# Expert 0's first layer in two halves within the last batch's attention, and a new order of the steps of all engines, in a decoder block with soft mixture of experts

## The chip, the cores and the metric

The kernel runs on all 8 cores of one Trainium2 chip. Each core computes 4 of the 32 sequences and exchanges nothing with the others. The metric is device time in microseconds (us) of the slowest core. Engines are called as in the profile: PE (TensorE), DVE (VectorE), ACT (ScalarE), POOL (GpSimd), SP (SyncE, which issues most DMAs).

## The reference

One pre-norm decoder block on x (32 sequences of 100 tokens, D=256), with a context of 361 keys a sequence:

```
x = x + self_attention(layernorm(x))            # causal, 16 heads of 16, rope
x = x + cross_attention(layernorm(x), ctx)      # 16 heads, 361 keys, biases
xn = rmsnorm-like normalisation of x, times gamma
logits = xn @ slot_embeds^T                     # 100 tokens x (8 experts x 128 slots), a sequence
dispatch = softmax over the tokens              # each slot mixes the tokens of its sequence
combine  = softmax over all 1024 slots          # each token mixes all slots
slots = dispatch^T @ xn
out_e = gelu(slots_e @ w1[e] + b1[e]) @ w2[e] + b2[e]      # hidden 1024, e = 0..7
x = x + combine @ out
```

All is float32. A product of two float32 matrices is computed in three passes (high parts by high parts, and each high part by the other's low part), so every operand is split: ACT rounds it ("round", the high part), DVE or POOL subtracts that from the whole ("leave", the low part).

## The kernel before

**Two blocks.** `attention_and_routing` does everything up to expert 0's dispatch weights for the core's four batches (0 to 3), then all engines meet at the end of the block, and `experts` runs the eight experts one after the other over all four batches (512 slot columns an expert: 4 batches by 128 slots).

**Order in the first block.** It is a software pipeline written out by hand. A call of `stages` on each engine takes lists of (step, lag, place): the lag says in which turn relative to the batch a step runs, and the place, from the strings `sa`, `cx`, `xa`, `rt`, where in the turn. The resulting program order of an engine is fixed; engines wait for each other by semaphores. A *turn* of cross attention does two things at once: for batch b+1 the scores of 16 heads (`c_scores`, L758) with their row maxima on DVE (`c_find_max`, L1045), and for batch b twelve units of transposed scores (`c_scores_t`, L771, "st0" to "st11"), their exponentials on ACT (L1271, the tile eT) and the product with the values (`c_weigh_values`, L785, "pv0" to "pv11").

**Between two turns** there is a chain. The 16 maxima are transposed by PE (`c_transpose_max`, L743), DVE makes the shifts from them (`c_make_shift`, L1051, tile t_sin), SP's DMA writes them into the rows of the queries (`place_shift`, qm_hi<-t_sin, L508), and only then may PE start st0 of the batch. The batch that has had its pv11 goes on to `c_copy_o_raw` (ACT), `c_transpose_back`, `c_divide`, `c_transpose_o`, `c_project_out` (L549), `c_add_to_x` (DVE), then to routing: `route_moments` (variance, L1103), `route_root` (ACT, L65 and L67), `normalise` (xn_tokens, L1109), `transpose_xn` (L830), `round_xnT`, `leave_xnT` (L1115), `first_logits`, `first_max`, `first_exp`, `invert_first_sum` and `first_transpose` (L848): the logits and dispatch weights of expert 0.

**Other work laid into the turns.** The slots' embeddings are transposed, rounded and left in four parts (`transpose_slots` L819, `round_slots` L1326, `leave_slots` L1093), one in each of four turns; after them `token_logits(b)` multiplies a batch's tokens with all slots (L86, four matmuls of 512 columns) and `find_max(b)` takes the row maximum over 1024 slots (L93). Before, all four token products lie behind the last batch's chain. Expert 0's w1 arrives by a 1 MB DMA (`load_w1`, w_raw) after the last `place_shift`, and ACT rounds it (`round_w1`, L1295) in the tail.

**The second block, before.** For expert 0: `fill_slots` (L1592, slots = dispatch by tokens, eight matmuls for each half of D), `round_slots` and `leave_slots` (L1808, L1701), `spread_nmax`; DVE also subtracts w1's low part (`leave_w1`, L1724) and splits w2 (L1717, L1719). Then for each expert e: `logits(e+1)` (L1574), `layer_1` (L1611: 8 hidden chunks of 6 matmuls of 512 columns), gelu twice on ACT (L1817, L1818: h, and h_hi rounded), `split_h` on DVE (L1709), `layer_2` (L1626: for each batch 24 matmuls of 256 columns), the next expert's dispatch (`exp_dispatch` L1788, `transpose_dispatch` L1582, `fill_slots(e+1)`) and `combine_batch` (L1642). The bias on the second layer's result is `add_bias` (L1733), its split runs on POOL (L1857, L1859), the sum into the result is `add_to_y` (L1737). For the next expert ACT rounds w1 (`round_w`, L1822) and DVE leaves its low part.

## Time and profile before

| | us |
|---|---|
| three timed runs: median (lowest to highest) | 429.68 (429.4 to 429.9) |
| the profiled execution's own time | 431.55 |
| its span on the slowest core (core 5), first to last instruction | 428.2 |
| spans of the eight cores | 420.9 to 428.2 |
| PE busy in the span | 377.8 (88%) |
| DVE, ACT, POOL busy | 267.5, 221.6, 124.1 |
| start of the last batch's first transposed scores (core 5) | 175.08 |
| the barrier between the blocks (core 5) | 202.15 |

The profile shows one execution on the slowest core. All times further down are microseconds from its first instruction. The trace names a group by line, engine, output tile and input tile; in brackets behind it stands the idle time of the engine ahead of it and what ended that. PEclk is the granted clock of TensorE: 1.00 is 2.4 GHz and 0.50 is 1.2 GHz, and a value in between is a mean over a stretch that has both.

### The profile page before, as it was taken

The numbers are of one execution on the slowest core, as the hardware profiler recorded it, in microseconds if no ns is written. First come the engines' busy times: TensorE is split into PE (matmuls) and PEld (weight loads), VectorE is DVE, ScalarE is ACT, GpSimd is POOL, SyncE is SP. The second block draws the span as 40 slices with busy tenths as digits, with TensorE's granted clock in tenths as the row PEclk, the third lists the DMA queues.
The fourth block names the chain that finished last, engine by engine and source line by source line (L and its number), as shares of the span: only waits on it lengthen the run. The fifth ranks groups of instructions, "written<-read, shape, count | busy, mean of one in ns | idle before, by whom it ended". The sixth has DMA issues, their size and how long they took to land.

```text
span 428.2 us, 7263 instructions; the slowest of 8 cores (420.9 to 428.2 us)
## 1 busy us (share of the span) xinstructions
PE 377.8 (88%) x2692; PEld 325.5 (76%) x2692; DVE 267.5 (62%) x513; ACT 221.6 (52%) x410; POOL 124.1 (29%) x160
## 2 busy tenths in 40 slices
PE   3657988978797887796999999999999999999995
PEld 1546767855575665664989899898998989989894
DVE  4726466476556755257666866668667675676734
ACT  3404444654243534352593773947838468385650
POOL 8913314255212200000006143061340613406430
PEclk9968999979568879796699999999999999999998
DMA  7866436332430200020323303233032221330001
GB/s 162 208 151 107 118 92 194 80 109 58 94 98 10 59 11 0 12 100 0 110 99 98 102 11 110 100 99 71 41 111 100 70 70 70 107 105 2 2 0 38
DMA packets 17979, 34.02 MB, mean 79 GB/s; under 512 B 8144, under 2 KB 12472, under 8 KB 15768
## 3 DMA queue, kind: packets, MB, share of 16 engines
q1 hardware_dynamic: 17432, 32.74, 28.0%
q0 software_dynamic: 512, 0.82, 0.8%
q8 instruction: 21, 0.34, 0.3%
q14 instruction: 14, 0.11, 0.1%
HBM read 23.63 MB, written 0.41 MB: 56 GB/s over the span
## 4 chain that ended last, share of the span: by engine, by line
PE 52%; DVE 1%; issue 0%
PE ex_p_e L1626 21%; PE ex_p_h L1611 21%; PE ex_p_c L1642 3%; PE ex_p_l L1574 2%; PE ex_p_x L1592 2%; PE ex_p_l L1592 2%; PE ex_p_l L1582 1%; PE ex_p_c L1562 0%; DVE ex_y L1737 0%; PE ex_p_c L1636 0%; DVE x_all L1744 0%; DVE ex_eo L1733 0%; DVE ex_inv L1742 0%
## 5 line engine op out<-in xcount | busy, mean ns | idle before, releaser
L1611 PE MATMUL ex_p_h<-ex_slots_hi,w_store 128*128 128x512 f32 x256 | 80.1, 395 | 0.0
L1626 PE MATMUL ex_p_e<-ex_w_hi,ex_h_hi 128*128 128x256 f32 x256 | 72.4, 283 | 0.0
L1626 PE MATMUL ex_p_e<-ex_w_hi,ex_h_lo 128*128 128x256 f32 x256 | 71.9, 281 | 0.0
L1626 PE MATMUL ex_p_e<-ex_w_lo,ex_h_hi 128*128 128x256 f32 x256 | 71.8, 281 | 0.0
L1709 DVE TENSOR_TENSOR ex_h_lo<-ex_h,ex_h_hi 128x512 fp32r<-128x512 f32 x64 | 43.3, 697 | 22.1 <-ACT ex_h_hi L1818 22.1
L1611 PEld LDWEIGHTS ex_p_h<-ex_slots_hi,w_store 128*128 128x128 f32 x256 | 47.8, 189 | 9.3
L1817 ACT ACTIVATE ex_h<-ex_p_h,b 128x512 f32<-128x512 f32 x64 | 44.2, 690 | 20.0 <-PE ex_p_h L1611 14.9
L1611 PE MATMUL ex_p_h<-ex_slots_lo,w_store 128*128 128x512 f32 x128 | 50.0, 390 | 0.0
L1626 PEld LDWEIGHTS ex_p_e<-ex_w_hi,ex_h_hi 128*128 128x128 f32 x256 | 48.3, 189 | 0.4
L1626 PEld LDWEIGHTS ex_p_e<-ex_w_hi,ex_h_lo 128*128 128x128 f32 x256 | 48.2, 188 | 0.3
L1626 PEld LDWEIGHTS ex_p_e<-ex_w_lo,ex_h_hi 128*128 128x128 f32 x256 | 48.3, 189 | 0.0
L1818 ACT ACTIVATE ex_h_hi<-ex_p_h,b 128x512 fp32r<-128x512 f32 x64 | 43.6, 681 | 0.0
L1045 DVE TENSOR_REDUCE k_rot<-p_s 100x1 f32<-100x361 f32 x64 | 32.5, 527 | 14.1 <-PE p_s L758 10.0
L1848 POOL CAST ex_combine_hi<-ex_combine 128x400 fp32r<-128x400 f32 x8 | 4.1, 516 | 113.9 <-ACT ex_combine L1802 113.9
L1271 ACT ACTIVATE eT<-p_e 120x400 f32<-120x400 f32 (+1 forms) x48 | 23.1, 503 | 27.0 <-PE p_e L771 26.7
L1857 POOL CAST ex_eo_hi<-ex_eo 128x258 fp32r<-128x258 f32 x30 | 27.7, 922 | 26.5 <-DVE ex_eo L1733 26.5
L1733 DVE TENSOR_TENSOR ex_eo<-ex_p_e,b 128x256 f32<-128x256 f32 x32 | 13.6, 425 | 30.3 <-PE ex_p_e L1626 29.9
L1611 PEld LDWEIGHTS ex_p_h<-ex_slots_lo,w_store 128*128 128x128 f32 x128 | 24.2, 189 | 5.6
L1859 POOL TENSOR_TENSOR ex_eo_lo<-ex_eo,ex_eo_hi 128x258 fp32r<-128x258 f32 x30 | 24.1, 803 | 2.4
L785 PE MATMUL p_o<-eT,c_v 120*32 120x100 f32 (+1 forms) x384 | 19.0, 307 | 4.7 <-ACT eT L1271 4.5
L1724 DVE TENSOR_TENSOR w_store<-w_raw,w_store 128x2048 fp32r<-128x2048 f32 x8 | 21.6, 2706 | 0.0
L1808 ACT ACTIVATE ex_slots_hi<-ex_p_x,gamma_col 128x512 fp32r<-128x512 f32 x8 | 5.5, 688 | 27.7 <-PE ex_p_x L1592 27.7
(281 smaller groups left out, 826.7 us busy)
## 6 DMA issues: line engine op xcount, KB each, us to landing
w_raw<-in_ffn_w_dram SPq DMA_DIRECT2D x16, 1024.0 KB, 5.1
qm_hi<-c_q_hi SPq DMA_DIRECT2D x32, 50.0 KB, 2.0
shared<-in_ctx_t_dram SPq DMA_DIRECT2D x4, 362.0 KB, 4.6
k_store<-c_k_hi SPq DMA_DIRECT2D x16, 90.5 KB, 2.1
b<-in_ffn_b_dram SPq DMA_DIRECT2D x8, 128.0 KB, 4.4
w_raw<-in_ffn_slots_dram SPq DMA_DIRECT2D x1, 1024.0 KB, 5.4
qm_hi<-s_q_hi SPq DMA_DIRECT2D x16, 50.0 KB, 2.9
qm_lo<-s_q_lo SPq DMA_DIRECT2D x16, 50.0 KB, 2.4
```

The source lines that it names most:

```text
L785: mm = pe.matmul(p_o[V2 * a:V2 * a + V2, t * S:(t + 1) * S], c_v[0:KEYS[n], b, n, VW * h:VW * h + V2], eT[0:KEYS[n], u % ER, a, :], start= ...
L1045: dve.tensor_reduce(c_nmax[:, h:h + 1], p_s[h % 2][0:S, 0:SC], X, ALU.max, negate=True).then_inc(c_max_ready, 1)
L1271: act.activation(eT[0:nk, u % ER].rearrange("k h q -> k (h q)"), p_e[u % 2][0:nk, 0:HP * S], ACT.Exp).then_inc(c_e_ready, 1)
L1592: mm = pe.matmul(to[:, b * P:(b + 1) * P], xn_tokens[:, b, c * P:(c + 1) * P], dispatchT[:, b, :], start=True, stop=True)
L1611: mm = pe.matmul(p_h[m % 3][:, 0:R], w[:, c, cols], a[:, c, :], start=n == 0, stop=n == 3 * DC - 1)
L1626: mm = pe.matmul(p_e[b % 2][:, 0:D], a[:, m, rows], w[:, m, :], start=m == 0 and n == 0, stop=m == HC - 1 and n == 2)
L1709: dve.tensor_tensor(h_lo[:, m, :], h[:, (HC * e + m) % 3, :], h_hi[:, m, :].bitcast(F32), ALU.subtract).then_inc(h_split, 1)
L1724: dve.tensor_tensor(first["w1_lo"][:], w1_raw[:].rearrange("p a b -> p (a b)"), first["w1_hi"][:].bitcast(F32), ALU.subtract).then_inc(w1_ ...
L1817: act.activation(h[:, (HC * e + m) % 3, :], p_h[m % 3][:, 0:R], ACT.Gelu, bias=b1[:, e, m:m + 1]).then_inc(h_ready, 1)
L1818: act.activation(h_hi[:, m, :], p_h[m % 3][:, 0:R], ACT.Gelu, bias=b1[:, e, m:m + 1]).then_inc(h_ready, 1)
L1857: pool.tensor_copy(eo_hi[:, b, :], eo[:, b, :]).then_inc(eo_split, 1)
L1859: pool.tensor_tensor(eo_lo[:, b, :], eo[:, b, :], eo_hi[:, b, :].bitcast(F32), ALU.subtract).then_inc(eo_split, 1)
```

## The change

**1. Expert 0's first layer in halves.** One half of expert 0's 512 slot columns (batches 0 and 1) is made while batch 3 is in its chain. New on PE: `fill_early(0)`, `fill_early(1)` (the slots of batches 0 and 1), six `half_layer(m)` of six matmuls of 256 columns each (hidden chunks 0 to 5), and `fill_early(2)`; on ACT `round_early`, on DVE `leave_early`. Behind the barrier are left `fill_last` (3 matmuls), the other half of chunks 0 to 5 and the whole of chunks 6 and 7 (`layer_1_first`). The banks of PSUM and the tiles of the slots are now shared by the two blocks.

**2. Weights of expert 0 split earlier.** w1's load moves on SP from behind the last `place_shift` to ahead of `place_shift(2)`; ACT rounds w2 in batch 1's turn and w1 in batch 2's turn (four quarters each), POOL leaves w2's low part in eight pieces in batch 2's turn, DVE leaves w1's in four quarters in batch 3's turn.

**3. Expert 0 and the step to expert 1, reordered.** `logits(1)` first; then the first layer's rest, `layer_2(0, b)` for all four batches in one go, and behind them `transpose_dispatch(1)`, two `combine_batch`, `fill_slots(1)`, one more `combine_batch` and `logits(2)` (before, these lay between the four batches of `layer_2`). Experts 1 to 7 stay as they were.

**4. Routing and slots.** The slots' embeddings are transposed two parts a turn, in batch 0's and 1's turns; `token_logits(0)` and `(1)` move into batch 3's turn; the row maximum over slots is taken in two halves (those of batches 2 and 3 as two instructions at separate places) and joined behind the barrier.

**5. Small reorderings within the turns**, on all engines; the two that the rows below show are `c_make_shift` on DVE and `route_root` on ACT.

The core of the diff:

```diff
-        sa = places("v q max k back st0 xn o pv0 st1 mx0 pv1 qk st2 mx1 out st3 mx2 pv2 pv3 mx3")
+        sa = places("v q max k back st0 st1 o pv0 xn mx0 pv1 out qk st2 mx1 st3 mx2 pv2 pv3 mx3")
-        rt = places("xn _ _ _ dispatch _ _ moments scale _ _")
+        rt = places("xn _ _ _ dispatch _ _ _ moments scale _")
...
-                    (CROSS, [(c_place_q, -1, xa["qT"]), (place_shift, 1, xa["max"]), (only(B - 1, load_w1), 1, xa["slots"])])], *STEPS)
+                    (CROSS, [(c_place_q, -1, xa["qT"]), (place_shift, 1, xa["max"]), (only(1, load_w1), 1, xa["slots"])])], *STEPS)
...
+            def fill_early(b):
+                pe.wait_ge(firstT_ready, b + 1)
+                if b < 2:
+                    pe.wait_ge(c_shift_ready, B)
+                else:
+                    pe.wait_ge(slots_left, DC)
...
+            def half_layer(m):
+                if m == 0:
+                    pe.wait_ge(slots_left, DC)
+                    pe.wait_ge(w_left, W_XO + PARTS)
+                    pe.wait_ge(max_ready, 2)
...
+                three_passes(to, [(w_of(w, c), a[:, c, 0:2 * P]) for c in range(DC) for w, a in (
+                    (w1_hi, slots_hi), (w1_lo, slots_hi), (w1_hi, slots_lo))])
...
+            def leave_w1(i):
+                dve.wait_ge(w_rounded, W_2 + PARTS + i)
...
+                dve.tensor_tensor(w1_lo[:, cols], stage_1f[:, cols], w1_hi[:, cols].bitcast(F32), ALU.subtract).then_inc(w_left, 1)
...
-            cross_part = [(c_make_shift, 1, xa["max"]), (leave_slots, 1, xa["slots"]), (c_divide, 2, xa["back"]),
+            cross_part = [(c_make_shift, 1, xa["max"] - 0.026), (in_pair(leave_slots, 0), 1, xa["early_slots"]), (in_pair(leave_slots, 1), 1, xa["slots"] + 0.1),
+                          (c_divide, 2, xa["back"]),
...
+            def leave_w2(i):
+                pool.tensor_tensor(first["w2_lo"][:, cols], stage_2f[:, cols], first["w2_hi"][:, cols].bitcast(F32), ALU.subtract)
...
-            fill_slots(0, 0)
-            fill_slots(0, 1)
+            fill_last(0)
+            fill_last(1)
+            logits(1)
+            layer_1_first(0)
+            layer_1_first(1)
             spread_nmax()
-            for e in range(E):
+            for m in range(2, HC):
+                layer_1_first(m)
+            for b in range(B):
+                layer_2(0, b)
+            transpose_dispatch(1)
+            combine_batch(0, 0)
+            combine_batch(0, 1)
+            fill_slots(1, 0)
+            fill_slots(1, 1)
+            combine_batch(0, 2)
+            for e in range(1, E):
```

**How rows move, place 1: DVE at the end of the turn in which batch 3's maxima are taken** (k_rot is the row maximum of a head, t_sin the shift of batch 3, snT_lo a part of the slots, route_store the low part of batch 2's xnT). Before, with the waits of each row:

```order
L1109 TENSOR_SCALAR xn_tokens<-x_all,mv,norm_term 100x256 [waits scale_refined]
L1093 TENSOR_TENSOR snT_lo<-p_x,snT_hi 128x512 [waits snT_rounded]
L1045 TENSOR_REDUCE k_rot<-p_s 100x1 [waits c_s_made] x3
L1115 TENSOR_TENSOR route_store<-p_q,route_store 128x2x100 [waits xnT_rounded]
L1051 TENSOR_TENSOR t_sin<-p_x,kinds 16x200 [waits c_q_hi_placed0,c_maxT_made]
```

The same place of the change:

```order
L1155 TENSOR_SCALAR xn_tokens<-x_all,mv,norm_term 100x256 [waits scale_refined]
L1091 TENSOR_REDUCE k_rot<-p_s_y 100x1 [waits c_s_made]
L1097 TENSOR_TENSOR t_sin<-p_x,kinds 16x200 [waits c_q_hi_placed0,c_maxT_made]
L1161 TENSOR_TENSOR route_store<-p_q_c,route_store 128x2x100 [waits xnT_rounded]
```

The shift stands ahead of route_store, and the slots' part and two of the three maxima queued behind it are gone from this place. In the three turns before, two maxima of the next batch stand directly ahead of the shift both before and after the change, and the first of them waits for the transposed maxima (c_maxT_made).

**Place 2: ACT in batch 2's turn** (eT are the exponentials of units, norm_term the root of the routing). Before:

```order
L1354 COPY shared<-p_q 100x128 [waits firstT_made,k_rotated,q_rotated]
L1271 ACTIVATE eT<-p_e 121x400 [waits c_pv_unit,c_sT_made]
L65 ACTIVATE norm_term<-var 100x1 [waits squares_ready]
L67 ACTIVATE norm_term<-norm_term 100x1 [waits scale_rooted]
L1271 ACTIVATE eT<-p_e 120x400 [waits c_pv_unit,c_sT_made] x2
L1326 CAST snT_hi<-p_x 128x512 [waits snT_made]
```

The same place of the change (w_store is w1's high part, in quarters):

```order
L1366 CAST w_store<-w_raw 128x512 [waits c_sT_made,c_v_made,w1_in]
L1341 ACTIVATE eT<-p_e_h 121x400 [waits c_pv_unit,c_sT_made]
L1441 COPY shared<-p_q_c 100x128 [waits firstT_made,k_rotated,q_rotated]
L1341 ACTIVATE eT<-p_e_h 120x400 [waits c_pv_unit,c_sT_made]
L1366 CAST w_store<-w_raw 128x512 [waits c_sT_made,c_v_made,w1_in]
L1341 ACTIVATE eT<-p_e_h 120x400 [waits c_pv_unit,c_sT_made]
L65 ACTIVATE norm_term<-var 100x1 [waits squares_ready]
L67 ACTIVATE norm_term<-norm_term 100x1 [waits scale_rooted]
L1341 ACTIVATE eT<-p_e_h 121x400 [waits c_pv_unit,c_sT_made]
```

The root stands behind two more exponentials than before, with quarters of w1 between them.

**Place 3: PE in the last batch's chain** (w_store and kT_store hold the weights of expert 0 and the slots; p_t the projections). Before, from the transposes of batch 3's result on:

```order
L549 MATMUL p_t<-xw_o_lo,oT_hi 100x256 
L848 MATMUL p_q<-ident,shared 100x128 [waits first_exps,first_softmax]
L86 MATMUL p_e<-snT_hi,route_store 100x512 [waits snT_rounded,xnT_rounded,c_e_ready,c_max_ready]
L86 MATMUL p_e<-snT_hi,route_store 100x512 x3
L86 MATMUL p_s<-snT_hi,route_store 100x512 [waits xnT_rounded,snT_rounded,max_ready]
L86 MATMUL p_s<-snT_hi,route_store 100x512 x3
L830 MATMUL p_q<-ident,xn_tokens 128x100 [waits firstT_ready,xn_ready]
```

The change, from pv11 of the last batch on:

```order
L556 MATMUL p_s_y<-kT_store,w_store 128x256 [waits max_ready,w_left,slots_left]
L556 MATMUL p_s_y<-kT_store,w_store 128x256 x5
L804 MATMUL p_t_l<-ident,o_raw 100x128 [waits c_x_added,c_o_raw_ready]
L804 MATMUL p_t_l<-ident,o_raw 100x128 x3
...
L556 MATMUL p_s_y<-kT_store,w_store 128x256 x6
L810 MATMUL p_t_l<-ident,o 128x100 [waits c_divided]
L810 MATMUL p_t_l<-ident,o 128x100
L556 MATMUL p_s_y<-kT_store,w_store 128x256 x6
```

Three half layers stand within the chain of pv11, transposes and projection; the first waits for three things (the slots' low part, w1's low part, the row maxima of batches 0 and 1).

## Rows read from the trace of the kernel before

**Rows 1.** Chain of waits that ended last: start us, us, what

```profile
202.19 2.05 PE ex_p_x L1592 x8
...
221.33 5.70 PE ex_p_e L1626 x48
...
230.67 0.89 PE ex_p_x L1592 x8
```

**Rows 2.** Windows: from:to, length, busy PE PEld DVE ACT POOL, PEclk, DMA share, GB/s

```profile
134.60:155.30 20.70, 17.13 (x169) 13.48 (x169) 13.56 (x38) 8.88 (x23) 2.78 (x5) 0.84 0.15 35
...
175.10:188.40 13.30, 11.87 (x134) 8.61 (x134) 3.14 (x11) 7.24 (x18) 0.00 (x0) 0.74 0.18 59
188.40:202.15 13.75, 9.53 (x44) 6.56 (x44) 10.03 (x25) 4.49 (x14) 0.00 (x1) 0.80 0.06 23
202.15:235.99 33.84, 33.80 (x204) 31.49 (x205) 21.85 (x30) 19.57 (x28) 9.08 (x10) 0.88 0.30 98
235.99:263.14 27.15, 27.15 (x183) 25.14 (x183) 18.74 (x28) 17.44 (x25) 8.25 (x10) 1.00 0.28 83
```

**Rows 3.** Windows again, cut where the granted clock changes

```profile
176.40:183.10 6.70, 6.70 (x67) 5.23 (x66) 1.40 (x5) 2.77 (x7) 0.00 (x0) 0.51 0.01 2
183.10:196.80 13.70, 10.26 (x97) 6.77 (x96) 8.29 (x25) 7.30 (x19) 0.00 (x0) 0.99 0.22 78
196.80:210.30 13.50, 11.64 (x43) 10.29 (x44) 7.62 (x13) 3.98 (x8) 2.00 (x2) 0.50 0.27 87
```

**Rows 4.** Waits from 100 to 202: us in total, times, longest us

```profile
PE p_e L771 <- DMA qm_hi<-t_sin: 5.5, 4, 1.8
...
PE p_o L785 <- ACT eT L1271: 4.5, 7, 1.6
```

**Rows 5.** Timeline of DVE at three ends of turns: start us, us, line

```profile
130.50 0.97 DVE L1045 TENSOR_REDUCE k_rot<-p_s 100x1 f32<-100x361 f32 x2 [0.71 <-PE p_x L743]
...
151.44 0.35 DVE L1115 TENSOR_TENSOR route_store<-p_q,route_store 128x200 fp32r<-128x200 f32 x1
...
171.60 0.37 DVE L1115 TENSOR_TENSOR route_store<-p_q,route_store 128x200 fp32r<-128x200 f32 x1 [1.42 <-ACT route_store L1332]
```

**Rows 6.** Timeline of PE: batch 3's transposed maxima

```profile
170.93 0.25 PE L743 MATMUL p_x<-ident,k_rot 100*128 100x100 f32 x1
```

**Rows 7.** DMA issues: the shifts (150 to 180), the weights (page)

```profile
qm_hi<-t_sin SPq DMA_DIRECT2D x2, 100.0 KB, 2.8
...
w_raw<-in_ffn_w_dram SPq DMA_DIRECT2D x16, 1024.0 KB, 5.1
```

**Rows 8.** Timeline of ACT: the root, and a cast of 512 columns

```profile
144.04 0.20 ACT L65 ACTIVATE norm_term<-var 100x1 f32<-100x1 f32 x1 [1.87 <-DVE var L1103]
...
146.21 0.59 ACT L1326 CAST snT_hi<-p_x 128x512 fp32r<-128x512 f32 x1 [0.94 <-PE p_x L819]
```

**Rows 9.** Timeline of PE: pv7 in the same turn

```profile
144.93 0.38 PE L785 MATMUL p_o<-eT,c_v 120*32 120x100 f32 x8 [1.39 <-ACT eT L1271]
```

**Rows 10.** Timeline of PE in the tail

```profile
195.88 0.39 PE L830 MATMUL p_q<-ident,xn_tokens 100*128 100x100 f32 x2 [1.86 <-DVE xn_tokens L1109]
```

**Rows 11.** Timeline of ACT in expert 0: a gelu, table, rounding of w1

```profile
212.97 0.69 ACT L1817 ACTIVATE ex_h<-ex_p_h,b 128x512 f32<-128x512 f32 x1
...
222.65 1.28 ACT L1788 ACT_TABLE_LOAD   x1
...
224.81 1.90 ACT L1822 CAST w_store<-w_raw 128x2048 fp32r<-128x2048 f32 x1
```

**Rows 12.** Timeline of DVE in expert 0: w1's low part

```profile
202.25 2.29 DVE L1724 TENSOR_TENSOR w_store<-w_raw,w_store 128x2048 fp32r<-128x2048 f32 x1
...
227.40 2.76 DVE L1724 TENSOR_TENSOR w_store<-w_raw,w_store 128x2048 fp32r<-128x2048 f32 x1
```

**Rows 13.** Timeline of POOL in expert 0

```profile
227.27 0.74 POOL L1859 TENSOR_TENSOR ex_eo_lo<-ex_eo,ex_eo_hi 128x258 fp32r<-128x258 f32 x1
227.96 2.46 POOL L1857 CAST ex_eo_hi<-ex_eo 128x258 fp32r<-128x258 f32 x1
```

More of the change, by code:

```diff
@@ L135, in attention_and_routing @@
         t_cos = first["shared"][2]
-        w_o_hi = sb("w_o_hi", [P, DC, D], F32R)
-        w_o_lo = sb("w_o_lo", [P, DC, D], F32R)
+        w_o_hi, w_o_lo, xw_v_hi, xw_v_lo = (part(first["w2_hi"], DC * D * i, D) for i in range(4))
+        slots_hi, slots_lo = first["slots_hi"], first["slots_lo"]
         kept_logits, dispatch, dispatchT = expert_rows(first["shared"])
@@ L375, in attention_and_routing @@
         firstT_ready = sem("firstT_ready")
+        slots_made, slots_rounded, slots_left = (first[n] for n in ("slots_made", "slots_rounded", "slots_left"))
         block = ctx.enter_context(nc.Block())
@@ L421, in only, with in_pair @@
             return lambda b: stage(*which) if b == batch else None
+        def in_pair(stage, which):
+            return lambda b: stage(2 * b + which) if 2 * b < QUADS else None
         def after_first(stage):
@@ L1150, in _ @@
                           (invert_first_sum, 0, xa["o"] + 0.002)]
-            route_part += [(only(turn, find_max, b), 0, place) for b, (_, (turn, place)) in enumerate(FILLING)]
+            cross_part += [(only(B - 1, find_max, 0), 1, xa["pv1"] + 0.002), (only(B - 1, find_max, 1), 1, xa["pv7"] + 0.115),
+                           (only(B - 1, leave_early), 1, xa["st11"] + 0.003), (only(B - 1, find_half_max, 2, 0), 2, rt["moments"] + 0.01),
+                           (only(B - 1, find_half_max, 2, 1), 2, rt["scale"] + 0.01)]
+            cross_part += [(only(B - 1, leave_w1, i), 1, xa[f"st{3 * i}"] + 0.001) for i in range(PARTS)]
+            route_part += [(only(B - 1, find_half_max, B - 1, 0), 0, xa["back"] + 0.002),
+                           (only(B - 1, find_half_max, B - 1, 1), 0, xa["o"] + 0.016)]
             stages([(0, self_part), (CONTEXT, context_part), (CROSS, cross_part), (ROUTE, route_part)], *STEPS)
@@ L1515, in experts @@
         c_ready = sem("c_ready")
[L1516 to L1518 removed]
+        slots_made, slots_rounded, slots_left = (first[n] for n in ("slots_made", "slots_rounded", "slots_left"))
         h_made = sem("h_made")
@@ L1531, in experts, with job @@
         AFTER = [0] * (E - 1) + [3]
+        HALF = 2 * P
+        EARLIER = 3
+        EARLY = [(p_e[m // 2] if m < 4 else p_h[2])[:, m % 2 * HALF:m % 2 * HALF + HALF] for m in range(6)]
+        LATE = [(p_h[0], p_h[1], p_x)[m // 2][:, m % 2 * HALF:m % 2 * HALF + HALF] for m in range(6)]
+        WHOLE = {6: p_c, 7: p_h[2]}
+        JOBS = 6 + HC
+        def job(e, m):
+            return JOBS + HC * (e - 1) + m
         def last(e, b):
@@ L1613, in layer_1, with layer_1_first @@
                 mm.then_inc(h_made, 1)
+            def layer_1_first(m):
+                whole = m in WHOLE
+                if m == 0:
+                    pe.wait_ge(slots_left, 2 * DC)
+                    pe.wait_ge(slots_rounded, 2 * DC)
+                if m == 6:
+                    pe.wait_ge(nmax_ready, 1)
+                if m == 7:
+                    pe.wait_ge(h_ready, 2 * 6)
+                to = WHOLE[m][:, 0:R] if whole else LATE[m]
+                of = slice(0 if whole else HALF, R)
+                cols = slice(m * P, (m + 1) * P)
+                n = 0
+                for c in range(DC):
+                    for w, a in ((w1_hi, slots_hi), (w1_lo, slots_hi), (w1_hi, slots_lo)):
+                        mm = pe.matmul(to, w[:, c, cols], a[:, c, of], start=n == 0, stop=n == 3 * DC - 1)
+                        n += 1
+                mm.then_inc(h_made, 1)
             def layer_2(e, b):
-                if b == 0:
-                    pe.wait_ge(w2_split, e + 1)
-                    pe.wait_ge(w2_lost, e + 1)
+                if b == 0 and e:
+                    pe.wait_ge(w2_split, e)
+                    pe.wait_ge(w2_lost, e)
                 if b >= 2 or e:
```

324 lines of the change are left out of this document (216 added, 108 removed).

## The prediction

> **What bounds the kernel now.** I read the chain of waits first, then windows, then the lists of waits, then timelines around the stalls. The chain is plain at its end: from 202.19, just behind the barrier, to the last instruction it is one piece of PE work [rows 1]. So a microsecond of PE work that leaves expert 0 is worth a microsecond, as long as no other engine takes its place. Expert 0 takes 33.84 us up to expert 1's logits(2) at 235.99, and an undisturbed expert 27.15 [rows 2]. PE is busy all the way through both; the difference is expert 0's own fills and logits(1), and a clock of 0.88 against 1.00.
>
> Ahead of the barrier no single engine bounds it. In the turn from 134.6 PE is busy 17.13 of 20.70 us, in the last turn 11.87 of 13.30, in the tail 9.53 of 13.75 [rows 2]. Two kinds of stalls on PE come back there: the wait for the shift's DMA ahead of st0 (5.5 us in four), and waits of pv for an exponential (4.5 us in seven) [rows 4]. Third, the granted clock goes up and down: 0.51 from 176.4 to 183.1 with PE busy throughout, 0.99 from 183.1 to 196.8 with PE busy 10.26 of 13.70, 0.50 from 196.8 to 210.3 [rows 3]. The stretches at 0.5 are the lower of the two levels, 1.2 GHz; PE work there takes twice its time.
>
> **The change part by part.** Signs: minus is a gain.
>
> *T1, the shift.* For batches 0 and 1 nothing changes: two maxima stand ahead of the shift on DVE before (0.97 us at 130.50) and after, and the first waits for the transposed maxima [rows 5]. For batch 2 the low part of xnT, 0.35 us at 151.44, no longer stands ahead: -0.35. For batch 3 it stood ahead too, at 171.60, and waited 1.42 for ACT, though PE's transposed maxima were there at 170.93 + 0.25 = 171.2 [rows 5, 6]; the shift, made at 171.9, can go at 171.4: -0.5. Together **-0.9**, with bounds 0 (st0 then waits for the clock or SP) and -2.0 (if the queue ahead of the maxima shrinks as well).
>
> *T2, the root.* ACT's root waited 1.87 us for DVE's variance at 144.04, with the exponentials of the next units behind it, and PE's pv7 then stood 1.39 us for one of them; the same stall in the next turn, 1.6, is the longest in the list [rows 4, 8, 9]. With two exponentials ahead of it the root stops nobody: at most -3.0. Part returns, as PE is busy 17.13 of 20.70 and at low clock takes longer for what follows. I take **-2.2**, bounds -0.8 and -3.0. What is late next is xn_tokens, which PE wants only at the turn's end.
>
> *T3, fewer steps in the last turns.* Slots' parts are gone from two turns and doubled in two; PE's work is the same in sum, DVE's queue ahead of batch 3's last maxima is shorter by one part. **-0.4** (0 to -1.2).
>
> *Casts added.* ACT gets eight casts of 512 columns in batches 1's and 2's turns, 0.59 each by the slots' cast [rows 8]: 4.7 us. ACT is busy 8.88 of 20.70 in such a turn [rows 2], so they go into its idle time, but each can hold the exponential behind it by up to 0.59. **+0.6** (0 to +2.0). DVE's four quarters of w1 in batch 3's turn lie where DVE is busy 3.14 of 13.30 [rows 2]: nothing, for the price of one quarter of 2.29 [rows 12] ahead of a step if that cover is gone. The load of w1 on SP, ahead of place_shift(2): one issue, landing 5.1 us later against 2.8 for a shift [rows 7]; it is issued right behind the last queries, well ahead of the shift: nothing, and at most +2.3 (5.1 less 2.8) if the shift had to stand behind it.
>
> *T4, batch 3's turn and the tail.* Added on PE: six half layers of 6 matmuls of 256 columns. 48 such matmuls take 5.70 at full clock, 0.119 each [rows 1]; 36 take 4.3. Two of four token products move from the tail into the turn. The half layers partly fill waits: the tail has 13.75 - 9.53 = 4.2 us of idle PE [rows 2], 1.86 of it for xn_tokens [rows 10]. On the path: the first half layer stands ahead of the transposes of batch 3's result and waits for leave_early; by my walk through the order it costs some 0.9 us there, and the two behind it little, as they cover waits for DVE. Given back: two products ahead of the last routing, ACT's whole rounding of w1 and half a maximum. At full clock the barrier comes 0.5 earlier; but the tail's mean clock is 0.80, so two fifths of its time are at 1.2 GHz, and two fifths of 4.3 added once more is +1.7. **+1.2**, bounds -0.5 and +4 (all half layers at low clock).
>
> *T5, expert 0 behind the barrier.* PE loses 4.3 us of matmuls and five eighths of the fills. But the order is changed so that the step to expert 1 is a chain through ACT and DVE. From the barrier: two short roundings, a table load (1.28), six half pairs of gelus (half of 0.69 and some start: 0.4 each, twice), two whole pairs (1.4 each), six half pairs: ACT is done some 16.5 us in. Then a table load, two exponentials (0.5 each), the rounding of expert 1's w1 (1.90) [rows 11]: 20.7. DVE's low part of w1 takes 2.29 alone and 2.76 beside POOL [rows 12]: 23.2. POOL's split of the result and two combinations follow: 25.1. Two fills of 0.89 [rows 1], rounding and leaving: logits(2) at 28.9, against 33.84. So -4.9 at full clock, and PE waits several us in the handover, where before it worked. The first 8 us before ran at low clock [rows 3]; with PE work halved there by waits, about half of the 4 us that this cost comes back as cost: +1.8. **-3.0** (-0.3, if clock falls in the handover gaps too; -5.3, if it stays up).
>
> One rule weighs on the added POOL work. POOL's cast took 2.46 us at 227.96, beside DVE's 227.40 to 230.16, and DVE's op itself 2.76 for 2.29, beside POOL's 227.27 to 228.01 [rows 12, 13]: each looks as if it stood until the other was through. The Trainium skill, "SBUF — State Buffer", section "SBUF: two separate sides", calls the port pair that both engines share an exclusive lock for a whole instruction, where DVE has two SBUF inputs and POOL reads SBUF; the trace agrees, by those two rows. By that rule, three root terms of DVE held by one of the added POOL ops each would make the sum -2.5 (rival B has the price).
>
> **Sum.** -0.9 -2.2 -0.4 +0.6 +1.2 -3.0 = **-4.7**. The profiled span 428.2 becomes 423.5, its execution 431.55 becomes 426.85; that execution lies 1.87 above the median of the three timed runs, 429.68, which by the same sum becomes **425.0**. The terms' bounds, combined as independent, give about 421 to 428.5 for this case alone.
>
> **Rivals.**
> *A, the clock holds.* Half layers fill gaps in the tail, so the clock isn't cut anew: T4 -0.5, T5 -4.9, and half of the 3.4 us that a stretch like 176.4 to 183.1 costs [rows 3] is saved: -0.9 -2.2 -0.4 +0.6 -0.5 -4.9 -1.7 = -10.0, **419.7**. For it: clock stays 1.00 in experts, where PE never rests. Against: 176.4 to 183.1 was also unbroken PE work, at 0.51.
> *B, the turns don't pay.* PE's next step waits for something else, or POOL's eight pieces (0.74 each by 258 columns [rows 13]) hold DVE's root terms, three of which would cost 2.2. A quarter of T1 to T3 is left: -0.9 +0.6 +1.2 -3.0 = -2.1, **427.6**.
> *C, the halves don't do what they say.* PE's work leaves expert 0, but the chain through ACT and DVE takes its place, and PE's wait in the handover brings low clock into expert 1: T5 -0.3, sum -2.0, **427.7**.
> *D, slower: the clock falls in batch 3's chain.* The mechanism: the first half layer waits for three things in front of the transposes; if PE then runs at 1.2 GHz from 183 to 197, where it had 0.99, its 10.26 us of work take twice that, of which 3.4 us of idle time [rows 3] take up a part: +6.8; the half layers add 4.3 again. T4 is -0.5 + 11.1 = +10.6, the sum -2.9 + 10.6 - 3.0 = +4.7, **434.4**. It decides from where the clock costs over 7.3 us more (the other terms give -6.4, and 0.9 is what can be told from nothing). For it: the clock fell twice between 176 and 197 with less work [rows 3]. Against: the wait is short.
>
> **How the numbers follow.** Forecast 0.43, A 0.20, B 0.16, C 0.11, D 0.10. The predicted time is the likeliest case's, 425.0. From 418.0 to 429.0 lies all but the lower part of A and D, about 2 in 10. A measurement of this kernel tells 0.2% (0.86 us) from no change: faster below 428.8, slower above 430.5. Faster has the forecast, A, and most of B and C: 0.86; same the upper ends of B and C: 0.04; slower D: 0.10.
>
> **What would show it.** T1: the wait at st0 of batch 3 under 1.4 us, that of batches 0 and 1 as before, 1.2 to 1.3. T2: no wait of over 0.5 us at pv7 for the exponentials. T4: from st0(3) to the barrier 26 to 30 us against 27. T5: from barrier to logits(2) 29 to 32 us, with PE idle several us ahead of fill_slots(1). Experts 1 to 7 at 27.15 each. Wrong it would be above all if PE's clock in the last turn and tail differs much from 0.74 and 0.80, or if ACT isn't what the handover waits for.

## The result and the profile after

The change takes 425.5 us (median; 424.28 to 430.08), the kernel before 429.4 in the runs beside it: a ratio of 0.9926, 95% interval [0.9901, 0.9951], so 3.2 us less (2.1 to 4.3) by the ratio; the medians alone differ by 3.9. The forecast was 425.0 with a range of 418.0 to 429.0. The profiled execution took 425.29, its span is 423.5 on core 1, the eight cores' spans 418.4 to 423.5.

The whole agrees with the forecast, its parts less so. Four points in the program cut the span into stages: the first transposed scores of batch 1 and of batch 3 (st0), the barrier, and the start of logits(2) and logits(3). Each number is the mean over the eight cores, in us, read from the timelines of PE:

```
                           before   change
start to st0(1)            132.35   132.33
st0(1) to st0(3)            40.12    38.89
st0(3) to barrier           27.12    27.78
barrier to logits(2)        33.23    28.59
logits(2) to logits(3)      27.10    27.34
logits(3) to end           165.15   165.89
sum = mean span            425.07   420.82
```

Nearly all of the gain stands in expert 0 (-4.64). The turns gave 1.23, the last batch's chain cost 0.66, and the seven experts that were not touched cost 0.24 + 0.74 = 0.98. The two turns went different ways: that of batch 1, which now has two of the slots' parts, is 1.19 longer (20.41 to 21.60), that of batch 2 is 2.42 shorter (19.71 to 17.29). (The expectations of e2 and e5 count expert 1 from the end of the row ahead of it, which makes it 0.16 longer: 27.5 and 32.6 there are 27.34 and 32.47 here.)

The chain of waits of the change, core 1, from the barrier (start us, us, what):

```profile
201.66 0.46 PE p_x L1692 x2
...
203.65 1.69 PE p_e_h L1744 x12
...
211.91 0.69 ACT ex_h L2000
...
217.57 1.28 ACT L1969
...
219.41 0.44 ACT ex_combine L1983
...
220.50 1.26 POOL ex_combine_lo L2044
221.76 2.47 POOL ex_eo_hi L2051
...
225.17 0.58 PE p_q_c L1777 x3
...
226.89 0.89 PE p_x L1704 x8
...
230.24 1.35 PE p_t_l L1678 x6
```

Before, this stretch was PE work without a break [rows 1]. Now the path leaves PE at 211.9 for ACT's gelus, the table load (217.57) and the exponentials, passes through POOL, and comes back to PE at 225.2. Beside POOL's cast of 2.47 us DVE makes the low part of expert 1's w1:

```profile
221.66 2.29 DVE L1881 TENSOR_TENSOR w_store<-w_raw,w_store 128x2048 fp32r<-128x2048 f32 x1 [0.49 <-ACT w_store L2005]
```

logits(2) starts 28.58 us behind the barrier; the prediction's walk gave 28.9 at full clock.

Windows of the change on core 1, for the turn of batch 1, that of batch 2, the last chain, and expert 0, then the last 4 us ahead of the barrier and the first 8 behind it (columns as in [rows 2]):

```profile
133.45:156.75 23.30, 21.63 (x174) 16.73 (x174) 13.39 (x36) 10.90 (x26) 8.29 (x13) 0.65 0.26 77
156.75:173.81 17.06, 15.27 (x154) 11.43 (x153) 11.07 (x33) 10.19 (x28) 0.00 (x0) 0.79 0.04 7
173.81:201.66 27.85, 24.57 (x220) 19.03 (x220) 16.12 (x44) 10.25 (x31) 0.04 (x1) 0.88 0.01 1
201.66:230.24 28.58, 25.23 (x193) 23.71 (x193) 16.71 (x35) 20.83 (x40) 10.15 (x12) 1.00 0.35 120
...
197.66:201.66 4.00, 3.39 (x15) 2.51 (x13) 1.90 (x5) 0.83 (x4) 0.04 (x1) 0.57 0.00 0
201.66:209.66 8.00, 8.00 (x60) 7.53 (x61) 5.35 (x14) 7.09 (x16) 1.96 (x2) 1.00 0.62 186
```

The granted clock is the column behind the five engines. In expert 0 it is 1.00 where it was 0.88 [rows 2]: the 8 us at 1.2 GHz behind the barrier are gone. PE is busy 25.23 us there in place of 33.80; some 4 of these 8.6 us are the clock (8 us at half speed), the rest is fewer matmuls, and 3.3 us of waits came in. The low clock has not gone altogether: before, it lasted from 196.8 to 210.3 [rows 3], 5.4 us ahead of the barrier and 8 behind; now it is 0.57 in the last 4 us ahead of the barrier (0.57 to 0.60 on the eight cores) and 1.00 behind it.

In the turn of batch 1 the clock is 0.65 where it was 0.84, and PE is busy 21.63 us where it was 17.13. This core is one of the three lowest: the eight have 0.65 to 0.85 in that turn, where they had 0.83 to 0.91, and 0.70 to 0.79 in the turn of batch 2, where they had 0.83. The turns have fewer waits and more time at 1.2 GHz. On the two cores of the change that have 0.84 and 0.85 in batch 1's turn, it takes 19.93 and 19.84 us; before, the cores at 0.84 took 20.73 to 20.78. At the same clock this turn is thus 0.8 to 0.9 shorter.

What PE waited for from 130 to 202 (us in total, times, longest), and its timeline at three places:

```profile
PE p_e_h L779 <- DMA qm_hi<-t_sin: 1.9, 2, 1.0
PE p_o_h L793 <- ACT eT L1341: 1.5, 2, 1.1
```

```profile
173.81 0.85 PE L779 MATMUL p_e_h<-qm_hi,qm_lo 112*121 112x200 f32 x4 [0.98 <-DMA qm_hi<-t_sin]
...
187.67 0.99 PE L556 MATMUL p_s_y<-kT_store,w_store 128*128 128x256 f32 x6 [0.90 <-DVE kT_store L1192]
...
195.81 0.39 PE L841 MATMUL p_q_c<-ident,xn_tokens 100*128 100x100 f32 x2 [0.62 <-DVE xn_tokens L1155]
```

Batch 3's wait for its shift fell from 1.8 [rows 4] to 0.98. Over the eight cores the waits for the shift are 1.03, 0 and 0.68 us for batches 1, 2 and 3, where they were 1.28, 1.15 and 1.75: batch 2's is gone on every core, batch 3's is 0.97 to 0.99 on five cores and 0.19 on three.

The second line of the list is the root once more. In batch 1's turn ACT still waits for the variance, and the product of a later unit for the exponential behind it:

```profile
147.29 0.20 ACT L65 ACTIVATE norm_term<-var 100x1 f32<-100x1 f32 x1 [0.85 <-DVE var L1149]
```

```profile
148.66 0.38 PE L793 MATMUL p_o_h<-eT,c_v 121*32 121x100 f32 x8 [1.06 <-ACT eT L1341]
```

This wait is 1.04 to 1.06 us on all cores, and 0.43 to 0.44 in batch 2's turn; pv7's waits of 1.4 [rows 9] and 1.6 [rows 4] are gone.

The first half layer waits 0.90 for the slots' low part, as the prediction's walk had it (some 0.9); the wait for xn_tokens in the tail fell from 1.86 [rows 10] to 0.62. Yet the chain is no shorter: half layers and the early slots stand in it now.

### The profile page after: what moved, and what is told of

Same layout as the page of the kernel before. It is cut to its first block, busy times and chain, and to the rows that moved or that the text cites. A ratio compares the mean times of both kernels' runs of the same rounds, so it can differ in the third digit from the quotient of the medians.

```text
span 423.5 us, 7396 instructions; the slowest of 8 cores (418.4 to 423.5 us)
## 1 busy us (share of the span) xinstructions
PE 379.6 (90%) x2728; PEld 324.2 (77%) x2728; DVE 266.0 (63%) x525; ACT 225.2 (53%) x431; POOL 127.8 (30%) x168
## 4 chain that ended last, share of the span: by engine, by line
PE 47%; ACT 2%; POOL 1%; DVE 1%; issue 0%
PE p_s_y L1761 19%; PE p_e_h L1724 14%; PE p_o_h L1724 5%; PE p_q_c L1777 3%; PE p_t_l L1678 2%; PE p_t_l L1704 1%; PE p_x L1704 1%; PE p_e_h L1744 1%; ACT ex_h L2000 1%; PE p_t_l L1686 1%; ACT ex_h_hi L2001 1%; POOL ex_eo_hi L2051 1%; DVE ex_y L1894 0%; PE p_x L1744 0%; PE p_o_h L1744 0%; PE p_q_c L1744 0%
## 5 line engine op out<-in xcount | busy, mean ns | idle before, releaser
L1761 PE MATMUL p_s_y<-w_hi,ex_h_hi 128*128 128x256 f32 x256 | 72.6, 284 | 0.0
L1761 PE MATMUL p_s_y<-w_hi,ex_h_lo 128*128 128x256 f32 x256 | 71.5, 279 | 0.0
L1761 PE MATMUL p_s_y<-kT_store,ex_h_hi 128*128 128x256 f32 x256 | 71.3, 279 | 0.0
L1724 PE MATMUL p_e_h<-kT_store,w_store 128*128 128x512 f32 x252 | 63.2, 395 | 0.0
L1868 DVE TENSOR_TENSOR ex_h_lo<-ex_h,ex_h_hi 128x512 fp32r<-128x512 f32 (+1 forms) x70 | 44.7, 654 | 26.0 <-ACT ex_h_hi L2001 26.0
L1724 PEld LDWEIGHTS p_e_h<-kT_store,w_store 128*128 128x128 f32 x252 | 46.7, 188 | 10.1
L1761 PEld LDWEIGHTS p_s_y<-w_hi,ex_h_lo 128*128 128x128 f32 x256 | 48.1, 188 | 0.4
L1761 PEld LDWEIGHTS p_s_y<-w_hi,ex_h_hi 128*128 128x128 f32 x256 | 48.1, 188 | 0.4
L1761 PEld LDWEIGHTS p_s_y<-kT_store,ex_h_hi 128*128 128x128 f32 x256 | 48.1, 188 | 0.0
L1091 DVE TENSOR_REDUCE k_rot<-p_s_y 100x1 f32<-100x361 f32 x64 | 32.6, 527 | 13.8 <-PE p_s_y L766 8.6
L1890 DVE TENSOR_TENSOR ex_eo<-p_s_y,b 128x256 f32<-128x256 f32 x32 | 13.5, 423 | 26.2 <-PE p_s_y L1761 25.4
```

The source lines that it names most:

```text
L1091: dve.tensor_reduce(c_nmax[:, h:h + 1], p_s[h % 2][0:S, 0:SC], X, ALU.max, negate=True).then_inc(c_max_ready, 1)
L1724: mm = pe.matmul(p_h[m % 3][:, 0:R], w[:, c, cols], a[:, c, :], start=n == 0, stop=n == 3 * DC - 1)
L1761: mm = pe.matmul(p_e[b % 2][:, 0:D], a[:, m, rows], w[:, m, :], start=m == 0 and n == 0, stop=m == HC - 1 and n == 2)
L1868: dve.tensor_tensor(h_lo[:, m, cols], h[:, n % 3, cols], h_hi[:, m, cols].bitcast(F32), ALU.subtract).then_inc(h_split, 1)
L1890: dve.tensor_tensor(eo[:, b, 0:D], p_e[b % 2][:, 0:D], b2[:, e % 2, :], ALU.add).then_inc(e_ready, 1)
```

## The experiments

Twelve kernels. Given are the ratio to the kernel before with its interval, and for stages the means over the eight cores of the profiled execution, as above.

**e1 and e2: what paces the step to expert 1.** The edit of e1, on POOL in expert 0:

```diff
+                ahead = 2 if e == 0 else 0
+                for b in range(ahead):
+                    split_eo(e, b)
...
-                for b in range(B):
+                for b in range(ahead, B):
```

> The change, but in expert 0 POOL splits the biased results of batches 0 and 1 ahead of the combination weights, not behind them. In the change these splits stand behind two splits of the weights and then 2.5 us beside DVE's low part of w1, and the first combination of expert 0 waits for them. Theory (POOL paces the step to expert 1): from the barrier to logits(2) 26.9 to 27.2 us in place of 28.6, the whole 1.4 to 1.7 us shorter than the change, some 0.989 of the kernel before. Rival (DVE paces it: the first sum into the result stands behind w1's low part anyway): 28.3 to 28.6, no difference to the change (0.9926).

0.9863 [0.9847, 0.9878]. From the barrier to logits(2) 26.99 us on average (26.97 to 27.00), 1.60 less than in the change, and nothing of it was given back behind. POOL paced the step. (The whole is 2.7 us below the change, more than the 1.4 to 1.7 expected. Most of the 1.1 beyond the step stands in the turns and the last chain, 38.59 and 27.22 for 38.89 and 27.78; the edit does not touch them, and their clock differs between cores and executions.) The chain in e1, core 5:

```profile
218.85 1.81 ACT w_store L2005
220.69 2.29 DVE w_store L1881
...
223.70 0.60 PE p_q_c L1777 x3
...
227.65 1.36 PE p_t_l L1678 x6
```

POOL is off the path; the next in line is the rounding of expert 1's w1 on ACT and its low part on DVE. e2 adds an edit on PE (and the like on DVE, for the sums):

```diff
             combine_batch(0, 0)
-            combine_batch(0, 1)
             fill_slots(1, 0)
             fill_slots(1, 1)
-            combine_batch(0, 2)
+            combine_batch(0, 1)
```

with `combine_batch(0, 2)` behind the first chunk of expert 1's first layer, and the fourth combination, which stood there, behind the second.

> As the run before it, and expert 1's slots are filled, rounded and left ahead of the second and third combination of expert 0, which go behind logits(2). Theory (a chain of ACT, DVE and POOL paces the step, so each piece of work taken out of it counts in full): from the barrier to logits(2) 25.7 to 26.2 us, 2.4 to 2.9 us under the change, 0.986 to 0.987 of the kernel before. Rival (what is moved out only lands in front of expert 1's first layer, which needs DVE and PE as well): logits(2) earlier, but from there to the end longer by as much, the whole as in the run before it.

0.9970 [0.9950, 0.9989]. logits(2) came at 26.26, close to the theory's 25.7 to 26.2, but expert 1 took 32.47 in place of 27.34, so neither theory nor rival gives the whole. The reason stands in PE's timeline of core 0 and in the window behind it:

```profile
236.03 0.53 PE L1777 MATMUL p_q_c<-ex_eo_hi,ex_combine_hi 128*100 128x258 f32 x1 [3.06 <-DVE ex_y L1895]
```

```profile
235.00:240.00 5.00, 3.97 (x12) 3.31 (x13) 2.00 (x5) 0.41 (x1) 0.00 (x0) 0.66 0.58 210
```

PE's fourth combination waited 3.06 us for a sum on DVE, which I had put behind the 3.5 us of splitting w2, and behind that wait the granted clock was 0.66 for 5 us. One badly placed sum cost 5.1 us, some seven times the 0.7 that the edit brought.

**e5: the same with that sum ahead of the splitting,** two lines on DVE:

```diff
+                if e == 1:
+                    add_to_y(0, 2)
```

> As e2, but DVE adds the third combination of expert 0 to the result directly behind the shifts for expert 2 and ahead of its 3.5 us of splitting w2, so that PE's fourth combination no longer waits for it within expert 1's first layer (3.06 us in e2, with the granted clock at 0.66 behind that wait). Theory (that wait was all that spoiled e2): from the barrier to logits(2) 26.2 us, from there to logits(3) 27.5 in place of 32.6, the whole 0.984 to 0.986 of the kernel before. Rival (taking combinations out of the step only moves their place, as PE has to do them anyway): like e1, 0.986 to 0.988.

0.9848 [0.9804, 0.9893]: logits(2) at 26.25, expert 1 in 27.67. The wait was what spoiled e2. A part comes back (0.33 in expert 1), so against e1 the two stages gain 0.41; the whole can't be told from e1.

**e3: the half layers behind the barrier.** The six `half_layer` leave the last chain; `experts` does them ahead of `logits(1)`, and ACT's early gelus wait for them.

```diff
+            for m in range(6):
+                half_behind(m)
...
+                act.wait_ge(nmax_spread, m // 2 * 2 + 2)
...
-                    act.wait_ge(nmax_spread, 1)
+                    act.wait_ge(nmax_spread, 7)
```

> The change, but the six half layers of batches 0 and 1 are done behind the barrier, ahead of logits(1), and not within the last batch's chain. Everything else stays, the early slots and weights too. Theory (half layers fill waits in the tail, and with them PE keeps the full clock across the barrier): from st0 of batch 3 to the barrier 26.0 to 27.0 us in place of 27.8, from the barrier to logits(2) 4.3 us of PE work more at full clock (32.9), and up to 4 more if the clock is down behind the barrier again; the whole 3 to 7 us over the change, so 1.000 to 1.009 of the kernel before. Rival (the chain of ACT and DVE behind the barrier paces expert 0 and hides the PE work): 0 to 1 us over the change.

1.0067 [1.0042, 1.0092], about 6 us over the change and slower than the kernel before. The last chain became 1.19 shorter (26.59), expert 0 became 7.14 longer (35.73). PE's work explains 4.3 of it; of the rest, 1.8 is the clock, as the windows of core 3 show around the barrier at 199, and 1.0 is left over:

```profile
192.50:199.00 6.50, 3.90 (x13) 2.45 (x12) 2.50 (x7) 1.16 (x5) 0.05 (x1) 0.50 0.00 0
199.00:206.00 7.00, 7.00 (x44) 7.00 (x45) 1.16 (x5) 4.53 (x9) 0.91 (x1) 0.74 0.62 170
206.00:215.00 9.00, 9.00 (x65) 8.47 (x64) 4.22 (x10) 4.06 (x10) 1.04 (x1) 1.00 0.38 117
```

With the half layers gone from the tail, the clock is 0.50 for the 6.5 us ahead of the barrier, and behind it 0.74 for 7 us: 3.6 of these 7 us at 1.2 GHz, which costs 1.8. So the half layers do two things: they fill waits, and with them the stretch at 1.2 GHz around the barrier is shorter and ends ahead of expert 0. The numbers of the theory are borne out, its words only in part: PE does not keep the full clock up to the barrier in the change, where it is 0.57 in the last 4 us. Nor do half layers ensure it behind the barrier: five cores in e6 and three in e7 have 0.93 or 0.94 in expert 0 with the half layers in place.

**e4, e6, e7: root and shift, each by itself.** e4 is the kernel before with the root alone moved as in the change:

```diff
-        rt = places("xn _ _ _ dispatch _ _ moments scale _ _")
+        rt = places("xn _ _ _ dispatch _ _ moments scale _ _"); rt_new = places("xn _ _ _ dispatch _ _ _ moments scale _")
...
-            route_part = [(round_xnT, 0, rt["xn"]), (route_root, -1, rt["moments"]), (first_exp, 0, xa["o"] + 0.001),
+            route_part = [(round_xnT, 0, rt["xn"]), (route_root, -1, rt_new["moments"]), (first_exp, 0, xa["o"] + 0.001),
```

> The kernel before with one edit alone: ACT takes the routing's root behind two more exponentials, as in the change. Theory of the prediction (T2): the waits of pv7 for an exponential (1.4 and 1.6 us) are gone, the turns of batches 1 and 2 are together 0.8 to 3.0 us shorter, likeliest 2.2: 0.993 to 0.998 of the kernel before. Rival (the wait is only moved: PE meets the clock or DVE's maxima instead): 0.999 to 1.001.

0.9989 [0.9972, 1.0007], no difference that can be told. But the stages moved: st0(1) to st0(3) 38.81 in place of 40.12 (1.31 less), the last chain 27.33 in place of 27.12 (0.21 more), barrier to logits(2) 34.00 in place of 33.23 (0.77 more). PE's waits in e4, core 5, and the window of batch 2's turn:

```profile
PE p_o L785 <- ACT eT L1271: 1.2, 4, 0.4
```

```profile
152.06:171.74 19.68, 17.11 (x158) 13.79 (x158) 11.46 (x32) 8.38 (x22) 0.00 (x0) 0.67 0.04 6
```

The long waits of pv7 are gone (0.4 at most), and in that turn the clock is 0.67 where the kernel before had 0.83 on the same core (in the turn from 155.34 to 175.08): PE is busy 17.11 us with the same instructions that took 15.42 there. Waits saved turned into time at 1.2 GHz, first in the turn and then behind the barrier, as the rival had it. The waits for the shift shrank with it, though the shift was not moved: 0.33 us for batch 2 and 1.12 for batch 3, where they were 1.15 and 1.75.

e6 is the change with the root at its old place on ACT (while DVE's variance stays where the change put it, later than before):

```diff
-        rt = places("xn _ _ _ dispatch _ _ _ moments scale _")
+        rt = places("xn _ _ _ dispatch _ _ _ moments scale _"); rt_old = places("xn _ _ _ dispatch _ _ moments scale _ _")
...
-            route_part = [(round_xnT, 0, rt["xn"]), (route_root, -1, rt["moments"]), (first_exp, 0, xa["o"] + 0.001),
+            route_part = [(round_xnT, 0, rt["xn"]), (route_root, -1, rt_old["moments"]), (first_exp, 0, xa["o"] + 0.001),
```

> The change, with ACT's root of the routing back ahead of two exponentials. Theory (T2 holds within the change): pv7 waits 1 to 1.6 us in the turns of batches 1 and 2 again, and the whole is 1 to 3 us over the change, 0.995 to 0.999 of the kernel before. Rival (as in e4, time saved there comes back through the clock or another wait): within 0.8 us of the change.

1.0123 [1.0082, 1.0165], 8.5 us over the change, far more than either theory. The turns took 43.81 (4.92 more), the last chain 29.38 (1.60 more), and expert 0 and 1 another 1.2. ACT's root waits, core 1, from 130 to 178, and the window of batch 2's turn:

```profile
ACT norm_term L65 <- DVE var L1149: 5.7, 2, 2.9
```

```profile
156.14:177.44 21.30, 18.68 (x155) 14.11 (x154) 10.81 (x30) 9.68 (x26) 0.00 (x0) 0.58 0.04 6
```

The two waits are 2.9 and 2.8 now, 1.9 each before [rows 8], as the variance comes later; and the clock is 0.58. So this doesn't undo the move cleanly: root and variance were moved together in the change, and the variance's later place without the root's costs. What the pair is worth there, no run shows.

e7 is the change with the shift behind the low part of xnT:

```diff
-            cross_part = [(c_make_shift, 1, xa["max"] - 0.026),
+            cross_part = [(c_make_shift, 1, xa["max"]),
...
```

> The change, with DVE making the shifts of batches 2 and 3 behind the low part of xnT again, as before. Theory (T1): st0 of batch 2 waits 0.3 to 0.4 us longer and that of batch 3 0.4 to 0.6; the whole 0.5 to 1.0 us over the change, 0.994 to 0.996 of the kernel before. Rival (PE's clock or the chain of the other batch sets the end of the turn): no difference.

0.9974 [0.9954, 0.9993], 2.1 us over the change. The wait at st0 of batch 3 grew by 0.76 on core 1, somewhat over the 0.4 to 0.6 expected, and the last chain behind it grew more; at st0 of batch 2 there is still no wait on six cores (0.22 and 0.26 on the others), against the 0.3 to 0.4 expected. Core 1:

```profile
173.46 1.13 PE L779 MATMUL p_e_h<-qm_hi,qm_lo 112*121 112x200 f32 x4 [1.74 <-DMA qm_hi<-t_sin]
```

```profile
173.46:203.70 30.24, 27.02 (x219) 21.11 (x220) 15.34 (x43) 10.29 (x31) 0.04 (x1) 0.78 0.00 1
```

The wait is 1.74 for 0.98; the chain behind it 30.24 for 27.85, at 0.78 for 0.88. Core 5, with the clock at 0.94 in both kernels, has 26.80 and 26.59. So the edit costs under 1 us by itself, and what makes it 2 is the clock. Core 5 has the same wait of 1.74, so the wait alone does not settle the clock behind it; what does, no run shows.

**e8: the casts.** Both casts write 8 columns of each quarter in place of 512:

```diff
-                act.copy(w1_hi[:, cols], stage_1f[:, cols]).then_inc(w_rounded, 1)
+                act.copy(w1_hi[:, cols][:, 0:8], stage_1f[:, cols][:, 0:8]).then_inc(w_rounded, 1)
```

> The change, with ACT's eight casts of w1 and w2 in the turns of batches 1 and 2 cut from 512 columns to 8, so that expert 0's high parts are left out but for these columns (what stood in memory is used in their place). Theory (the added casts hold exponentials, and this is why the turns gained less than forecast): those two turns are together 0.6 to 2.0 us shorter, the whole 0.987 to 0.991 of the kernel before. Rival (the casts lie in ACT's idle time): within 0.5 us of the change.

0.9896 [0.9858, 0.9935], inside the theory's range, but with an interval that overlaps the change's. The stages decide: the two turns took 38.75 against 38.89, which is 0.14 less, where the theory wants 0.6 to 2.0. Cores with the same clock agree as well: batch 1's turn takes 23.30 in both kernels at 0.65, and 19.64 for 19.84 at 0.85. So the casts cost at most 0.2, and the rival holds.

**e10 and e11: why the untouched experts got slower.** The first layer of an expert is 48 matmuls. In the kernel before, core 5, and in the change, core 1 (the chain of waits; between the pieces stands one combination):

```profile
264.24 1.37 PE ex_p_h L1611 x6
...
265.97 9.63 PE ex_p_h L1611 x42
```

```profile
260.58 1.40 PE p_e_h L1724 x6
261.97 1.40 PE p_o_h L1724 x6
263.37 2.80 PE p_e_h L1724 x12
```

Before 1.37 + 9.63 = 11.0 (0.229 each); now 1.39 + 7 times 1.40 = 11.2 (0.233 each). The change shares two things between the blocks: the slots' memory and the banks of PSUM. One edit for each:

```diff
+        AT = H * SCP - 2 * DC * B * P
-        first["slots_hi"], first["slots_lo"] = (first["kT_store"][:, HC * D + i * DC * B * P:HC * D + (i + 1) * DC * B * P].rearrange("p (c n) -> p c n", c=DC)
+        first["slots_hi"], first["slots_lo"] = (first["kT_store"][:, AT + i * DC * B * P:AT + (i + 1) * DC * B * P].rearrange("p (c n) -> p c n", c=DC)
...
-        first["banks"] = (*(pb(n, [P, 2, 512]) for n in ("p_s_y", "p_e_h")), *(pb(n, [P, 512]) for n in ("p_o_h", "p_q_c", "p_t_l", "p_x")))
+        single = [pb(n, [P, 512]) for n in ("p_o_h", "p_q_c", "p_t_l", "p_x")]
+        first["banks"] = (*(pb(n, [P, 2, 512]) for n in ("p_s_y", "p_e_h")), *single)
```

> The change, with expert slots (high and low parts) at other columns of the tile that they share with the attention's keys and w2's low part. In the change experts 2 to 6 take 27.2 us each, where the kernel before takes 27.1, and the first layer's 48 matmuls 11.2 in place of 11.0. Theory (where the slots lie in memory sets this): the 48 matmuls take another time than 11.2. Rival (it lies elsewhere): 11.2 again.

> The change, with the single banks of PSUM laid out ahead of the two pairs, so that the first layer of the experts writes other banks. Theory (which banks the first layer writes sets its time): the 48 matmuls of a first layer take another time than 11.2 us. Rival (it lies elsewhere): 11.2 again.

Slots elsewhere in the same tile (from column 3744 on, not 2048): 0.228 each, 10.96 in all, as this chain of core 5 shows, and expert 1, from logits(2) to logits(3), takes 27.07 for 27.34; from logits(3) to the end 164.28 for 165.89, 0.87 less even than in the kernel before. It is one execution, 423.29 us, but all its cores agree (27.06 to 27.07 against 27.33 to 27.36).

```profile
260.12 1.39 PE p_e_h L1724 x6
261.51 1.38 PE p_o_h L1724 x6
262.89 2.72 PE p_e_h L1724 x12
```

Other banks: 11.19 again, 27.35 and 165.90; one execution, 425.76 us. So it is where the slots lie in memory, not the banks. What about that place makes a matmul 0.005 us slower, no run shows.

**e9 and e12: a faster version.** e9 is e5 with the sixth half layer behind `first_transpose` on PE, and on DVE the first half maximum of batch 3 moved behind the dispatch weights, where the second stands already:

```diff
-            route_part += [(only(B - 1, half_layer, 5), 0, rt["xn"] + 0.053),
+            route_part += [(only(B - 1, half_layer, 5), 0, xa["out"] + 0.002),
...
-            route_part += [(only(B - 1, find_half_max, B - 1, 0), 0, xa["back"] + 0.002),
+            route_part += [(only(B - 1, find_half_max, B - 1, 0), 0, xa["o"] + 0.010),
```

> e5, and in the last batch's routing the sixth half layer goes behind expert 0's last transpose on PE, and both half maxima over the slots go behind the dispatch weights on DVE. Theory (the last chain before the barrier is row maxima and copies on DVE and ACT, and half layer and half maximum stand in front of them for nothing): from st0 of batch 3 to the barrier 0.3 to 0.6 us less than in e5. Rival (the two half maxima end last either way): no difference within 0.2.

0.9837 [0.9799, 0.9875]. The last chain took 26.66 against 26.91 in e5: 0.25, just under the range expected, between two executions whose clocks differ from core to core. On cores with the same clock there (0.93 to 0.94) it is 26.01 to 26.20 on four cores and 26.51 on a fifth, for 26.39 to 26.58 on six in e5: about 0.4, so the theory is the likelier one. e12 adds the slots' place of e10.

> e9 and the slots' place of e10 together. Theory (the gains stand in different stages and add up): the step to logits(2) 26.3 us behind the barrier as in e9, experts 2 to 6 at 27.0 as in e10 (0.26 each over seven experts, 1.8 us in all); the whole 0.977 to 0.982 of the kernel before. Rival (the granted clock takes back what one stage saves in another): 0.983 to 0.985, as e9.

0.9790 [0.9761, 0.9818]; 420.5 us median against 430.42 beside it. Barrier to logits(2) 26.22, logits(3) to the end 164.30: the gains add up. It is 9 us faster than the kernel before and some 5.8 faster than the change (0.9790 against 0.9926).

## Why the prediction came out as it did

- **The total** was near (425.0 for 425.5) and partly by errors that cancel: the turns gave less than forecast, expert 0 more, the later experts took 1.0 back. That part of the agreement is luck.
- **T1 (-0.9)**: the mechanism is right for batch 3, whose wait is shorter by 0.8 on core 1; e7 gets 0.76 back. Batches 0 and 1 wait about as before (1.17 and 0.90 us on core 1). For batch 2 it is not the mechanism: 0.35 was forecast, the whole wait of 1.15 is gone, and e7 leaves it gone. e4 has it at 0.33 by the root alone, so T1 and T2 shared waits that the sum counts as separate.
- **T2 (-2.2), T3 (-0.4), casts (+0.6)**: these with T1 were to give -2.9; from st0(1) to st0(3) it is -1.23, and nothing ahead of it. T2 was mis-sized as a term by itself: e4 has 1.31 less in the turns, not 2.2, and 0.98 of this was lost again in the last chain and behind the barrier. Two steps failed. One took part of T2 back only by PE's busy share and a low clock that stays where it was: what takes it back is that the granted clock falls (0.83 to 0.67 in e4's turn, 0.84 to 0.65 in batch 1's turn on core 1 of the change). The other is that the root stops nobody with two exponentials ahead of it: it holds in e4, but in the change, where the variance too comes later, 1.06 us of waiting are left in batch 1's turn. They are not the casts', as the wait is 1.05 in e8 too, which has next to none. The casts cost 0.14, not 0.6.
- **T4 (+1.2)** came as +0.66, inside its bounds, with the wait of 0.90 at the first half layer as walked. Its clock term was too dear: the chain's clock is 0.88 (0.87 to 0.94 on the eight cores), where 0.74 to 0.80 had been read before.
- **T5 (-3.0)** is two terms that it did not separate. To logits(2) it is -4.64, and 28.59 us lie below the 29 to 32 that were to show T5; the walk at full clock gave 28.9. The number was nearer than the path: the walk goes through ACT's rounding of w1 and DVE's low part to POOL's split, the trace from the exponentials to POOL's splits, and with these out of the way (e1) the path through w1 takes 26.99. The +1.8 for low clock behind the barrier was wrong: the clock is 1.00 there, and only without the half layers in the tail is it low again (e3, 0.74 for 7 us). And -0.3 to -5.3 took experts 1 to 7 as unchanged: they cost 0.98 more, 0.74 of it in experts 2 to 7, by the slots' place in memory (e10).
- **Rival A** (the clock holds) came true behind the barrier, but not in the turns or in the last 4 us of the tail. **Rival C** named the right place: the handover is paced by ACT, DVE and POOL, and e1 and e5 win 1.6 and 2.3 us there; but PE's wait in it did not lower the clock, which is 1.00 through expert 0 and 1.
- **Rival B's** POOL pieces held none of DVE's root terms. They run at the end of batch 1's turn (from 149.73 to 155.24 on core 1, 0.72 each), not in batch 2's, where the list of the change puts them; DVE's root terms there are done by 148.8. Where the engines do meet, in the handover, POOL's cast took 2.47 us beside DVE's low part of w1, and in e1, ahead of it, 0.40 to 0.59. The Trainium skill, "SBUF — State Buffer", section "SBUF: two separate sides", has one engine wait for the whole instruction of the other when DVE has two SBUF inputs and POOL reads SBUF. The trace agrees: DVE's op lasts from 221.66 to 223.95, POOL's cast until 224.23, and so a 0.4 us cast stood on the path for 2.47.
- **Rival D** did not happen: PE's clock in the last chain was higher than before, not lower. e7 shows something like it at 2 us: a longer wait, though at st0 of batch 3, and the chain at 0.78 on seven cores.

## What to carry to other kernels

When waits are taken out of a stretch whose granted clock changes, sum the PE work at both clocks before calling the wait a gain; and look for the stage where PE's work closes a gap ahead of a long PE stretch, since that is worth the work and the clock. After moving work to another engine's path, read the chain of waits again: here it named POOL's split at once, and one reordering there brought half as much as the whole change. A stage that nobody touched is worth a row in the table too: the later experts showed a cost of a memory layout that no wait shows.
